# Expert evictions of a top-2 mixture kernel: from one VectorE operation to a ScalarE copy and a GpSimd add

**Profiler page.** One profiled execution on the slowest core, in us unless ns is written; L12 is line 12 of the kernel. 1 busy time (PEld: TensorE's weight loads), 2 busy tenths in 40 slices (PEclk: granted clock), 3 DMA queues, 4 the chain that ended last, 5 costly groups with the idle time before them and its releaser, 6 DMA issues.

```text
span 2916.4 us, 26589 instructions; the slowest of 8 cores (2902.8 to 2916.4 us)
## 1 busy us (share of the span) xinstructions
PE 1905.3 (65%) x10144; PEld 911.8 (31%) x10144; DVE 998.3 (34%) x1456; ACT 545.0 (19%) x686; POOL 143.3 (5%) x265
## 2 busy tenths in 40 slices
PE   1454564754699448964498546984489645994496
PEld 0132221332244223432243322432234322442242
DVE  0233222343233433343233332334233432334333
ACT  1322111222003220122102220032201221032200
POOL 1000000000000000000000000000000000000000
PEclk8675677875799668986699657995599857996698
DMA  5530365520233113430134203341133302332131
GB/s 177 200 138 15 114 235 220 173 80 8 98 133 130 65 43 115 138 130 15 58 147 142 80 8 116 120 155 44 44 130 124 122 15 87 141 120 80 37 116 58
DMA packets 63346, 303.93 MB, mean 104 GB/s; under 512 B 8172, under 2 KB 8428, under 8 KB 43766
## 3 DMA queue, kind: packets, MB, share of 16 engines
q1 hardware_dynamic: 34326, 163.80, 16.5%
q0 software_dynamic: 28896, 138.43, 12.7%
HBM read 260.26 MB, written 41.94 MB: 104 GB/s over the span
## 4 chain that ended last, share of the span: by engine, by line
PE 54%; DMA 14%; DVE 13%; ACT 10%; issue 7%; DVEq 1%; POOL 0%; ACTq 0%; SPq 0%; POOLq 0%
PE q L906 26%; PE q L744 6%; PE q L381 5%; DMA wb<-ewT 4%; PE q L457 4%; DMA wb<-escr 4%; DMA xtl<-xT 3%; PE q L750 2%; PE q L463 2%; PE q L562 2%; ACT L835 1%; DVE x1f L764 1%; DVE x1f L891 1%; DMA out<-osb 1%; DVE S_f L634 1%
## 5 line engine op out<-in xcount | busy, mean ns | idle before, releaser
L906 PE MATMUL q<-wb,x1t_bf 128*128 128x512 bf16 x4096 | 934.4, 392 | 108.4 <-DVE x1f L891 59.6
L906 PEld LDWEIGHTS q<-wb,x1t_bf 128*128 128x128 bf16 x4096 | 409.4, 100 | 633.0 <-issue 182.0
L920 DVE SCALAR_TENSOR_TENSOR x1f<-q,w_all,x1f 128x1024 f32<-128x1024 f32 x256 | 328.2, 1283 | 472.9 <-PE q L906 472.8
L381 PE MATMUL q<-xt_bf,wb 128*128 128x512 bf16 x1024 | 242.8, 394 | 128.8 <-DMA wb<-escr 45.5
L744 PE MATMUL q<-wb,attnTb 128*128 128x512 bf16 x512 | 185.2, 542 | 42.4 <-ACT attnTb L735 42.4
L404 ACT ACTIVATE etmp<-q,bqc_s 128x512 f32<-128x512 f32 x64 | 45.0, 702 | 805.2 <-PE q L381 796.7
L381 PEld LDWEIGHTS q<-xt_bf,wb 128*128 128x128 bf16 x1024 | 101.4, 101 | 264.9 <-issue 157.3
L197 POOL DMA_DIRECT2D wb<-escr x126 | 67.4, 535 | 1767.3 <-PE q L906 767.7
L562 PE MATMUL q<-qt_bf,ktz 128*128 128x128 bf16 x512 | 53.3, 287 | 142.0 <-DVE qtz L540 142.0
L764 DVE TENSOR_TENSOR x1f<-q,x0c 128x1024 f32<-128x1024 f32 x32 | 39.2, 1225 | 301.4 <-PE q L750 301.4
L457 PE MATMUL q<-wb,xt_bf 128*128 128x512 bf16 x512 | 123.2, 396 | 13.0 <-DVE ktm_bf L444 13.0
(11 more groups left out here) (84 smaller groups left out, 1656.4 us busy)
## 6 DMA issues: line engine op xcount, KB each, us to landing
wb<-escr SPq DMA_DIRECT2D x70, 1024.0 KB, 5.0
wb<-escr POOLq DMA_DIRECT2D x70, 1024.0 KB, 7.1
wb<-ewT SPq DMA_DIRECT2D x16, 2048.0 KB
escr<-wb SPq DMA_DIRECT2D x12, 2048.0 KB, 8.1
xtl<-xT POOLq DMA_DIRECT2D x64, 256.0 KB, 3.3
x0c<-x POOLq DMA_DIRECT2D x32, 512.0 KB, 4.3
out<-osb POOLq DMA_DIRECT2D x32, 512.0 KB, 3.0
wb<-escr SPq DMA_DIRECT2D x56, 256.0 KB, 2.9
```

The lines of the kernel that those rows point to most:

```text
L381: fn = lambda e, src=src, k=k, f=f: e.matmul(quad[2 + (f % 4) // 2][:, ((f % 4) % 2) * 512:((f % 4) % 2 + 1) * 512], src[:, k * 1024 + f * ...
L906: fn = lambda e, src=src, k=k, c=c, qi=qi, hh=hh: e.matmul(quad[qi][:, hh * 512:(hh + 1) * 512], x1t_bf[:, c * 1024 + k * 128: c * 1024 + ...
L920: e.scalar_tensor_tensor(x1f[:, c * 1024:(c + 1) * 1024], quad[qi][:], w_all[:, c * 8 + e_i: c * 8 + e_i + 1], x1f[:, c * 1024:(c + 1) * 1 ...
```

**Timings so far.**

| | us |
|---|---|
| time, median of 3 | 2920.96 (2916.9 to 2921.71) |
| the profiled execution, its own time | 2918.0 |
| its span, slowest core | 2916.4 |
| spans of the eight cores | 2902.8 to 2916.4 |
| TensorE matmul busy | 1905.3 (65%) |
| VectorE busy | 998.3 (34%) |
| ScalarE busy | 545.0 (19%) |
| GpSimd busy | 143.3 (5%) |
| mean granted TensorE clock | 0.78 of full |

**Computes.**

```python
def attn(x):                       # 16 heads of 64, chunks of 128 tokens, causal linear attention
    q = elu(x @ Wq.T + bq) + 1;  k = elu(x @ Wk.T + bk) + 1;  v = x @ Wv.T + bv
    for each chunk:                # carries S (64x64 per head) and z
        num = tril(q k^T) v + q S
        den = sum(q * (cumsum(k) + z))
        out = num / den;  S += k^T v;  z += sum(k)
    return out @ Wo.T + bo

def ffn(x):
    gates = softmax(x @ gate_w.T + gate_b)          # 8 experts
    top_gates, top_idx = top_k(gates, 2)
    expert_out = einsum('bsh,eoh->bseo', x, expert_w) + expert_b
    return sum over the two of top_gates * expert_out[top_idx]

x = layernorm(x + attn(x))         # x: [8, 4096, 1024] f32
x = layernorm(x + ffn(x))
```

**Change tried.** The eviction of a bias or expert product was one VectorE operation, x1f = quad * weight + x1f, that read PSUM, added in place and set the quad free. Now ScalarE copies the quad, scaled by the gate weight, into one of two f32 temporaries (ffn_tmp), and this sets the quad free; GpSimd then adds the temporary to x1f. The temporary is free when its add is done, and the second layer norm waits for GpSimd's add instead of VectorE's operation. GpSimd's adds stand in the same queue as its DMA issues.

```diff
--- before.py
+++ after.py
@@ -126,6 +126,7 @@
     attn_bfp = [sb(f"attnb{j}", [128, 1024], BF16) for j in range(2)]
     attnT_bfp = [sb(f"attnTb{j}", [128, 1024], BF16) for j in range(2)]
     x1f = sb("x1f", [128, 4096], F32)
+    ffn_tmp = [sb(f"ffntmp{j}", [128, 1024], F32) for j in range(2)]
     x1c_bf = sb("x1c_bf", [128, 1024], BF16)
     x1t_bf = sb("x1t_bf", [128, 4096], BF16)
     o_sb = [sb(f"osb{j}", [128, 1024], F32) for j in range(2)]
@@ -331,7 +332,9 @@
     w_done = [0] * CPS
     w_bf_done = [0] * CPS
     wT_done = [0] * CPS
-    stt_val = [0] * CPS
+    stt_val = [None] * CPS
+    ffn_tmp_i = [0]
+    ffn_tmp_free = [[], []]
     stt_guard = [0] * CPS
     vxb_prev = [0]
     tail_state = {}
@@ -870,6 +873,21 @@
     ffnq = []
     ffn_done_c = [-1]
 
+    def acc_pool(c, evac_ev):
+        j2 = evac_ev[2]
+        B.wait("POOL", evac_ev[0], evac_ev[1])
+        if stt_val[c] is None:
+            B.wait("POOL", "cdv", x1_apply[c])
+        else:
+            B.wait("POOL", "cpl", stt_val[c])
+        B.wait("POOL", "dtap", tap_guard[0])
+        vadd = B.op("POOL", lambda e, c=c, j2=j2: e.tensor_tensor(
+            x1f[:, c * 1024:(c + 1) * 1024], ffn_tmp[j2][:],
+            x1f[:, c * 1024:(c + 1) * 1024], ALU.add), inc="cpl")
+        stt_val[c] = vadd
+        ffn_tmp_free[j2] = [("cpl", vadd)]
+        return vadd
+
     def emit_ffn_bias(c, qi):
         B.waits("PE", qwait(qi))
         B.wait("PE", "cdv", wT_done[c])
@@ -885,14 +903,14 @@
                 B.op("PE", fn)
             else:
                 vpe = B.op("PE", fn, inc="cpe")
-        B.wait("DVE", "cpe", vpe)
-        B.wait("DVE", "cdv", x1_apply[c])
-        B.wait("DVE", "dtap", tap_guard[0])
-        vstt = B.op("DVE", lambda e, c=c, qi=qi: e.scalar_tensor_tensor(
-            x1f[:, c * 1024:(c + 1) * 1024], quad[qi][:], 1.0,
-            x1f[:, c * 1024:(c + 1) * 1024], ALU.mult, ALU.add), inc="cdv")
-        stt_val[c] = vstt
-        qset(qi, (0, 1), [("cdv", vstt)])
+        j2 = ffn_tmp_i[0]
+        ffn_tmp_i[0] ^= 1
+        B.wait("ACT", "cpe", vpe)
+        B.waits("ACT", ffn_tmp_free[j2])
+        vac = B.op("ACT", lambda e, qi=qi, j2=j2: e.activation(
+            ffn_tmp[j2][:], quad[qi][:], AF.Copy), inc="cac")
+        qset(qi, (0, 1), [("cac", vac)])
+        acc_pool(c, ("cac", vac, j2))
 
     def emit_ffn_exp(s, e_i, c, qi):
         mat = 4 + e_i
@@ -912,21 +930,18 @@
                     vpe = B.op("PE", fn, inc="cpe")
                 else:
                     B.op("PE", fn)
-        B.wait("DVE", "cpe", vpe)
-        B.wait("DVE", "cdv", w_done[c])
-        B.wait("DVE", "cdv", stt_val[c])
-        B.wait("DVE", "dtap", tap_guard[0])
-        vstt = B.op("DVE", lambda e, c=c, qi=qi, e_i=e_i:
-                    e.scalar_tensor_tensor(
-                        x1f[:, c * 1024:(c + 1) * 1024],
-                        quad[qi][:],
-                        w_all[:, c * 8 + e_i: c * 8 + e_i + 1],
-                        x1f[:, c * 1024:(c + 1) * 1024],
-                        ALU.mult, ALU.add), inc="cdv")
-        stt_val[c] = vstt
-        qset(qi, (0, 1), [("cdv", vstt)])
+        j2 = ffn_tmp_i[0]
+        ffn_tmp_i[0] ^= 1
+        B.wait("ACT", "cpe", vpe)
+        B.wait("ACT", "cdv", w_done[c])
+        B.waits("ACT", ffn_tmp_free[j2])
+        vac = B.op("ACT", lambda e, c=c, qi=qi, e_i=e_i, j2=j2: e.activation(
+            ffn_tmp[j2][:], quad[qi][:], AF.Copy,
+            scale=w_all[:, c * 8 + e_i: c * 8 + e_i + 1]), inc="cac")
+        qset(qi, (0, 1), [("cac", vac)])
+        vadd = acc_pool(c, ("cac", vac, j2))
         if s == 0 and c == 0 and e_i == NE - 1:
-            emit_tap("ffn", x1f[:, 0:1024], [("cdv", vstt)])
+            emit_tap("ffn", x1f[:, 0:1024], [("cpl", vadd)])
 
     ffn_qi = [0]
     s_cur = [0]
@@ -954,7 +969,7 @@
         for c in range(CPS):
             g = 4 * s + c
             j = c % 2
-            B.wait("DVE", "cdv", stt_val[c])
+            B.wait("DVE", "cpl", stt_val[c])
             B.op("DVE", lambda e, c=c: e.bn_stats(
                 lnst2[:, 0:6], x1f[:, c * 1024: c * 1024 + 512]), inc="cdv")
             vb = B.op("DVE", lambda e, c=c: e.bn_stats(
@@ -1006,6 +1021,7 @@
         if stage >= 4:
             ffn_done_c[0] = -1
             for cc in range(CPS):
+                stt_val[cc] = None
                 ffnq.append(("b", cc))
             for e_i in range(NE):
                 for cc in range(CPS):
```

**After the run.** The kernel now needs 1.4% less time.

The change is faster by 1.4 per cent; that is clear of the noise, but less than 2 per cent. The ratio of the changed kernel's time to that of the kernel before is 0.9859 (95% interval 0.9825 to 0.9893), that is 2880 us against 2921.33 us; the median of all its ten runs is 2875.35 us. The profiled execution took 2869.91 us.

What follows compares the result with a forecast made beforehand. The prediction took TensorE to bound the long expert stretch, with the change mattering only where VectorE's queue blocks. Its sum was 2921 - 57 - 13 - 5 + 21 + 3 = 2870 us, range 2845 to 2902.

Steps and rivals of the forecast that it cites:

- the two large terms: Largest items in the forecast sum: -57 us for TensorE's waits behind VectorE's casts, +21 us for weight pieces issued later.
- the stall: Expert steps behind the next x block's casts: TensorE's waits for the late bias eviction, 59.6 us in seven places, gain 57 us.
- the attention stretch: Bias eviction on the path 24 times there, 1.22 us becoming about 1.03 us: -5 us.
- the end: Very end of the kernel: 2 to 3 us longer, counted as +3 us.
- the first block: Waits for weight loads there; the effect of the change was left at zero.
- the high chance given to "faster": Whole kernel: chance 0.89 of faster, against 0.04 for same and 0.07 for slower.
- restarts at half clock: After TensorE's stops, sixteen matmuls take 5.83 us instead of 3.65 us; seven times about 1.9 us, -13 us.
- catches up just in time: Behind the casts: GpSimd, its queue held some ten microseconds by transfers, adds the two temporaries soon enough; no separate size.
- The later weight pieces: First projection wave: GpSimd's pieces are issued after ScalarE's eviction and GpSimd's add, +3 us seven times, +21 us.
- The add: GpSimd's addition of a temporary: 1.0 to 2.9 us, say 2; from the skill 2.25 us, making the weight-piece cost +23 us.
- GpSimd would have paced the expert steps: Strongest way to slower: at 4.2 us in all 256 expert steps, about +140 us, about 3010 us; slower given 0.07.

**Why the prediction was right.**

The prediction was 2870 us, in a range of 2845 to 2902 us; the ratio gives 2880 us. The main cause of the measured outcome is the lifted stall: in seven blocks TensorE no longer waits for a bias eviction that stood in VectorE's queue behind eight casts, which wait for their transfers. When only those casts were moved between the expert steps, with every eviction left on VectorE, the kernel took 0.9755 of the time before, a larger gain than the change's 0.9859; when the change was put on top of that, the ratio rose to 0.9847. So neither a shorter eviction nor a less busy VectorE made the gain.

The forecast's terms added up to a gain of 51 us, and the stages in the traces add up to 51.0 us too. That is partly luck. The mechanism and the two large terms were right; but the forecast had the stall 5 us and the attention stretch 7 us too small, the Q waves 4 us too dear and the end wrong by some 4 us, and it left out the K waves (4.5 us), the first block (6.1 us) and the later expert stretches (7.0 us). These errors cancel. The ratio of all runs gives 41 us, with 51 us at the end of its interval. The gain, 1.4 per cent, is small, as the forecast's own 1.7 per cent was; the high chance given to "faster" holds only if faster means clear of the noise, not if it means 2 per cent or more.

- The stall, forecast as 57 us and 13 us for restarts at half clock, together 70 us: the stage from the last bias product to the third expert step lost 74.9 us. TensorE's waits behind the bias eviction were 59.6 us, so some 15 us are left for the restarts. In the block around 1110 us, in the kernel before, TensorE ran 3.78 us at a granted clock of 0.50 after its stop, which costs it half of that, 1.9 us; seven times that, an estimate from this one block, is 13 us. In the changed kernel the first 47 matmuls of that stretch took 12.46 us without a gap, and the granted clock behind them was 1.00.
- That GpSimd "catches up just in time": nearly. One wait of 0.64 us was left in the block that was looked at, and the expert stretches of the seven blocks behind the first took 7.0 us more, 4.1 us of it in one of them. With the adds on VectorE, which is held longer by the casts, they took 25.7 us more.
- The bias eviction in the attention stretch, forecast as 5 us for 24 places: TensorE's waits for it fell from 35.5 to 31.9 us, by 3.6 us. The stretch as a whole lost 12.0 us, but with only the bias products moved it lost 1.9 us. The rest was seen only where ScalarE also copied the expert products (11.6 us with the adds on VectorE, 7.3 us with the change on spread casts). What carries it is open, and part of it may be no effect of the change: the kernel with one GpSimd add put ahead of the weight pieces, where nothing in this stretch was touched, had it 4.7 us shorter too.
- The later weight pieces. GpSimd issues its share of the Q weights only after ScalarE's copy and its own add, and TensorE waits for them in the first wave of the Q projection. This was forecast as 21 us, three for each of seven blocks: 17.1 us. In six blocks it is 1.3 to 3.5 us, 2.8 us in the mean; in the block after the first it is 0.3 us. With one GpSimd add put there alone, all evictions on VectorE, the same waves took 17.9 us more. The same delay in the K waves, 4.5 us, is missing from the forecast.
- The add, estimated at 2 us from a memset of 0.96 us: 2354 ns. The Trainium skill (GPSIMD Engine Reference, section 3.1) had given 4497 ns at twice the width, an estimate of 2.25 us; the trace agrees within 5 per cent. It is far from the 4.2 us at which GpSimd would have paced the expert steps.
- The end, forecast as 2 to 3 us longer: the part behind the last weight load got 1.5 us shorter. The copy and the add of the last step do take longer than VectorE's operation. But VectorE used to start the last layer norms behind its own last eviction, and now it is done with the first chunk's statistics by then. This term had the wrong sign.
- The first block, left at zero: its expert stretch took 6.1 us more.

The timelines of the last evictions (start, length, engine, line, what, idle before), in the kernel before

```profile
2891.66 1.28 DVE L920 SCALAR_TENSOR_TENSOR x1f<-q,w_all,x1f 128x1024 f32<-128x1024 f32 x1 [2.17 <-PE q L906]
2892.87 0.68 DVE L958 BATCH_NORM_STATS2 lnst<-x1f 128x6 f32<-128x512 f32 x1
...
2896.56 0.81 DVE L973 TENSOR_SCALAR osb<-x1f,mnv,rstd 128x1024 f32<-128x1024 f32 x1 [0.18 <-DVE rstd L969]
```

and in the changed kernel

```profile
2844.86 1.11 ACT L938 ACTIVATE ffntmp<-q,w_all 128x1024 f32<-128x1024 f32 x1 [2.34 <-PE q L924]
...
2848.02 1.04 DVE L988 TENSOR_SCALAR osb<-x1f,mnv,rstd 128x1024 f32<-128x1024 f32 x1 [0.18 <-DVE rstd L984]
```

show it: from the start of the last eviction to the first normalised chunk it was 4.9 us and is 3.2 us.

**What to carry to other kernels.**

Look for what an eviction stands behind in its engine's queue, not for how long it takes: an engine that is a third busy can hold up TensorE when its queue waits for transfers. Before you move the eviction to another engine, try to move what blocks it: here that gave the gain without the price. And work put on an engine that also issues transfers delays them by its own length; where these pace the next stage, as the serial weight pieces do here, every microsecond is seen.

**What the runs showed of the hardware.**

A VectorE cast from f32 to bf16, 0.43 us otherwise, took up to 10.35 us where it met a row of GpSimd adds. In one block of the changed kernel a pair of such casts that started at 1098.18 us took 10.57 us: it started within the row of five adds that began at 1096.46 us and took 11.56 us, and ended 0.73 us after that row was over, time enough for the second cast. The longest such cast on each of the eight cores took 10.25 to 10.82 us. The instructions of that line in the changed kernel, their shortest, median and longest duration in ns,

```profile
L366 DVE CAST xt_bf<-xtl x64: 403/427/10350, 12.3 to 2425.4; 128x512 bf16<-128x512 f32 x64
```

and in the one with the adds on VectorE:

```profile
L366 DVE CAST xt_bf<-xtl x64: 403/427/428, 11.8 to 2427.2; 128x512 bf16<-128x512 f32 x64
```

The Trainium skill (SBUF — State Buffer, section "SBUF: two separate sides") says that VectorE and GpSimd share a port pair, which VectorE needs for an operation in a perf mode with two ports or with two inputs in SBUF, and that whichever starts first keeps it for its whole instruction. No row here shows the mode of the cast. The trace agrees that the cast is blocked rather than slowed, and shows more: it stayed blocked over several adds that followed each other. It held up nothing in that stretch: TensorE ran on from 1100.16 us for 50.02 us without a gap.
